# Four PSUM banks of a state-space mixer's output, divided by channels in place of sequences

## The chip, the core and the metric

The kernel runs on one core of one Trainium2 chip. The metric is device time in microseconds (us) of one execution. A core has five engines that run at the same time, each through its own instruction stream in order: TensorE (PE in the rows; its weight loads are PEld), VectorE (DVE), ScalarE (ACT), GpSimd (POOL) and SyncE (SP), which here only issues DMAs. They meet at semaphores: an instruction waits until a counter has reached a value, and another raises the counter when it has finished. TensorE writes its results to PSUM, which has eight banks of 128 partitions x 512 float32.

## What is computed

16 sequences of 128 tokens go through an embedding, a state-space mixer (512 inner channels, 16 states) with a residual, and then a top-2 mixture of 8 experts. The change touches only the scan of the mixer and the sum over its states:

```
dt = softplus(einsum('blr,dr->bld', dt, W_dt) + b_dt)
A = -exp(A_log)
deltaA = exp(dt[..., None] * A)
deltaBu = dt[..., None] * Bm[:, :, None, :] * xconv[..., None]
_, h = associative_scan(combine, (deltaA, deltaBu), axis=1)   # h = deltaA * h_before + deltaBu
y = einsum('bldn,bln->bld', h, Cm) + xconv * Dskip
y = y * silu(z)
out = einsum('bld,od->blo', y, W_out)
return out + residual
```

After it come a LayerNorm, the router and the experts: h = h + ffn(layernorm(h)).

## The kernel before

The 16 sequences are worked in NG = 4 groups of GT = 4. The 512 channels lie on the 128 partitions in ND = 4 blocks d, and the free dimension of a tile is 4 sequences x 128 tokens = 512. For each group g there are STEP_TILES = 64 tiles, one for each state n and block d, in the order u = 64 g + 4 n + d; v is the tile's number within its group. Every engine walks the same sequence of 256 slots; in each slot it does its share of one tile and, at slots given by tables of numbers (YT_AT, GATE_AT, MIX_FROM, ...), a piece of other work of the group before.

One tile takes this way:

- ACT, `with_b` (L676): multiplies the turned inputs of a state by B, 8 tiles ahead (W_LEAD).
- PE, `turn_back` (L1229): four 128x128 transposes into one of three banks `dbt_ps`, 3 tiles ahead (DSL). It waits for `wT_ready` and for the scan that used the bank three tiles before.
- ACT, `decay_of` (L682): exp(dt A), 4 tiles ahead (DECAY_LEAD).
- DVE, `scan_of` (L927): the scan over the tokens of four sequences.
- POOL, `product` (L497): h times C into one of GSL = 5 buffers `g_buf`. Before tile u it waits for scan u and for `g_used` to reach u - 4, so for the `y_add` of tile u - 5.
- PE, `y_add` (L1242): four transposes that add the product into PSUM, Y_LAG = 2 tiles behind. So the sum over the 16 states is taken in PSUM.

The sum y of a group stays in banks 0 to 3, `y_ps`, over all 64 tiles. Bank j holds sequence j, all four channel blocks side by side, so each `y_add` writes a quarter of each of the four banks, and no bank is complete before the last `y_add` of the group. Then `y_out` copies the banks to SBUF: at slot v = EVAC_AT = 2 of the next group ACT copies banks 0 and 1 (L687) behind its `with_b` and `decay_of` of that slot, and DVE copies banks 2 and 3 (L932) behind its scan. The first `y_add` of the next group (tile v = 0, in PE's slot v = 2) waits for all four copies (`y01_out`, `y23_out`), since it starts to overwrite the banks. PE works in order, so `turn_back` of the next slot stands behind it.

What follows of the group before, in the slots of the next: `turn_y` (L1262) turns y back for one block d at v = 4, 6, 8, 10, `gated` (L937) on DVE multiplies by silu(z) at v = 6, 8, 10, 12 and frees the bank for the next `turn_y`; `mix` (matmuls with W_out, in the helper at L1145) has 10 parts from v = 14 and 10 from v = 28; then norm, router logits, and for the next group `next_dtu` (L515, POOL), `turn_inputs` (L1220, PE) and `dtuT_copy` (L667, ACT) at v = 41 to 58. After the last group the same steps run one after another, with nothing beside them.

## Time and profile before

| | us |
|---|---|
| median of 3 runs (933.18 to 935.1) | 934.22 |
| the profiled execution | 933.45 |
| its span | 931.5 |
| PE busy in the span | 746.3 (80%) |
| ACT busy | 563.1 (60%) |
| DVE busy | 557.0 (60%) |
| POOL busy | 520.8 (56%) |
| mean granted TensorE clock | 0.917 |

The scans run from 194.0 to 555.2 us of the span; 187 us lie ahead of them (embedding, input projection, convolution, step sizes), and behind them the end of the mixer (to 595 us), the router and its lists (to 628 us) and the experts (to 931.5 us). In the rows a start is in us from the span's start; a number behind "x" counts instructions merged into a row; a bracket at the end says how long the engine sat idle just before, and whose end it had waited for. The granted clock is a share of full speed: 1.00 is 2.4 GHz, 0.50 is 1.2 GHz.

### The profile page before, as it was taken

The numbers are of one execution on the slowest core, as the hardware profiler recorded it, in microseconds if no ns is written. First come the engines' busy times: TensorE is split into PE (matmuls) and PEld (weight loads), VectorE is DVE, ScalarE is ACT, GpSimd is POOL, SyncE is SP. The second block draws the span as 40 slices with busy tenths as digits, with TensorE's granted clock in tenths as the row PEclk, the third lists the DMA queues.
The fourth block names the chain that finished last, engine by engine and source line by source line (L and its number), as shares of the span: only waits on it lengthen the run. The fifth ranks groups of instructions, "written<-read, shape, count | busy, mean of one in ns | idle before, by whom it ended". The sixth has DMA issues, their size and how long they took to land.

```text
span 931.5 us, 15296 instructions
## 1 busy us (share of the span) xinstructions
PE 746.3 (80%) x4818; PEld 633.2 (68%) x4819; DVE 557.0 (60%) x924; ACT 563.1 (60%) x845; POOL 520.8 (56%) x434
## 2 busy tenths in 40 slices
PE   0787796078887998799879986348999999999993
PEld 0333342067676887688768874348999999999992
DVE  2838683579978997899789982462333333333331
ACT  0256856489988898889888970005444444444430
POOL 4405255569997999799979990001333333333331
PEclk9987987589998999999989996779999999999997
DMA  6110000101111113411441330606422222222223
GB/s 127 25 22 1 1 2 1 32 25 57 47 46 43 49 47 136 131 51 47 136 121 51 102 113 1 182 13 199 127 34 36 43 34 34 34 39 40 34 28 107
DMA packets 45868, 55.85 MB, mean 60 GB/s; under 512 B 15408, under 2 KB 33328, under 8 KB 45664
## 3 DMA queue, kind: packets, MB, share of 16 engines
q1 hardware_dynamic: 37568, 42.97, 15.2%
q0 software_dynamic: 8256, 12.33, 8.2%
q8 instruction: 24, 0.39, 0.2%
q14 instruction: 20, 0.16, 0.1%
HBM read 45.71 MB, written 11.67 MB: 62 GB/s over the span
## 4 chain that ended last, share of the span: by engine, by line
PE 55%; ACT 20%; DVE 11%; POOL 6%; issue 5%; DMA 1%; SPq 1%; POOLq 0%; DVEq 0%; ACTq 0%
PE bank L1145 40%; ACT arena L676 8%; ACT arena L682 7%; PE bank L1229 7%; PE bank L1242 5%; DVE hT L927 2%; DVE arena L858 2%; POOL arena L462 1%; PE bank L1351 1%; DVE h_own L927 1%; POOL rstdg L449 1%; PE bank L1262 1%; DMA router_sb<-in_router 1%; SPq L322 1%; DVE arena L937 1%
## 5 line engine op out<-in xcount | busy, mean ns | idle before, releaser
L676 ACT ACTIVATE arena<-arena 128x512 f32<-128x512 f32 x256 | 181.4, 711 | 33.2 <-PE bank L1229 31.2
L682 ACT ACTIVATE arena<-arena 128x508 f32<-128x508 f32 x256 | 179.9, 706 | 11.1 <-DVE arena L908 11.1
L1229 PE MATMUL bank<-ident,arena 128*128 128x128 f32 x1024 | 161.4, 282 | 21.3 <-ACT arena L676 10.9
L927 DVE TENSOR_TENSOR_SCAN hT<-arena,bank 128x512 f32<-128x512 f32 x128 | 152.2, 1207 | 16.3 <-PE bank L1229 7.9
L546 POOL DMA_INDIRECT sums<-yt,to_u x39 | 61.9, 1588 | 174.2 <-DVE from_u L1097 85.9
L1229 PEld LDWEIGHTS bank<-ident,arena 128*128 128x128 f32 x1024 | 122.6, 145 | 44.1 <-ACT arena L676 23.5
L1145 PEld LDWEIGHTS bank<-xT,arena 128*128 128x128 f32 x1248 | 146.9, 194 | 7.2 <-ACT arena L748 3.4
L1145 PE MATMUL bank<-xT,arena 128*128 128x128 f32 x1248 | 147.4, 277 | 4.7 <-ACT xT L743 4.7
L1104 DVE TENSOR_TENSOR bank<-bank,b1T 128x512 f32<-128x512 f32 x78 | 54.6, 700 | 82.4 <-PE bank L1145 82.4
L748 ACT ACTIVATE arena<-arena 128x2048 f32 x39 | 74.5, 1910 | 37.4 <-SPq L406 29.8
L927 DVE TENSOR_TENSOR_SCAN h_own<-arena,bank 128x512 f32<-128x512 f32 x64 | 77.4, 1209 | 7.3 <-ACT arena L682 3.2
L1116 DVE TENSOR_TENSOR yt<-bank,h_res 128x256 f32<-128x256 f32 x39 | 16.6, 425 | 107.2 <-PE bank L1145 107.2
L927 DVE TENSOR_TENSOR_SCAN arena<-arena,bank 128x512 f32<-128x512 f32 x64 | 77.2, 1207 | 5.7 <-ACT arena L682 4.6
L1145 PE MATMUL bank<-arena 128*128 128x256 f32 (+3 forms) x224 | 67.7, 432 | 14.8 <-DVE arena L1084 10.0
L1145 PE MATMUL bank<-arena,hT 128*128 x320 | 72.5, 380 | 1.1 <-DVE yt L1118 1.1
L1242 PE MATMUL bank<-ident,arena 128*128 128x128 f32 x408 | 63.8, 280 | 11.0 <-ACT arena L687 7.4
L534 POOL DMA_INDIRECT xt<-expert_in,from_u x39 | 38.7, 993 | 59.2 <-DVE from_u L1097 47.9
L1145 PE MATMUL bank<-arena,hact 128*128 x304 | 68.8, 379 | 0.0
L756 ACT ACTIVATE hT<-bank 128x512 f32<-128x512 f32 x40 | 23.9, 597 | 72.3 <-DVE bank L1104 72.3
L497 POOL TENSOR_TENSOR arena<-hT,c_bc 128x512 f32<-128x512 f32 x51 | 65.4, 1293 | 1.8 <-DVE hT L927 0.9
L756 ACT ACTIVATE hact<-bank 128x512 f32<-128x512 f32 x38 | 22.7, 597 | 70.3 <-DVE bank L1104 70.3
L1145 PEld LDWEIGHTS bank<-arena,hT 128*128 128x128 f32 x320 | 59.2, 190 | 8.7 <-issue 1.5
(184 smaller groups left out, 1297.5 us busy)
## 6 DMA issues: line engine op xcount, KB each, us to landing
c_bc<-c_rows SPq DMA_DIRECT2D x64, 256.0 KB, 3.2
arena<-in_w SPq DMA_DIRECT2D x16, 1024.0 KB, 7.0
expert_in<-hact SPq DMA_DIRECT2D x4, 512.0 KB, 4.4
sums<-h_res SPq DMA_DIRECT2D x4, 512.0 KB, 5.3
arena<-in_w_in SPq DMA_DIRECT2D x1, 1024.0 KB, 5.3
h_res<-in_b SPq DMA_DIRECT2D x1, 1024.0 KB, 10.4
xt<-expert_in,from_u POOLq DMA_INDIRECT x39, 2.8
sums<-yt,to_u POOLq DMA_INDIRECT x39, 3.8
```

Of the source, the lines that this page charges most:

```text
L497: nc.gpsimd.tensor_tensor(g_buf[u % GSL], h_buf[u % HSL], c_bc[:, q % CSL, :], ALU.mult).then_inc(s["g_ready"], 1)
L534: nc.gpsimd.indirect_dma_start(out=xt[:, k, :], out_offset=None, in_=x2_dram, in_offset=bass.IndirectOffsetOnAxis(ap=from_u[k][:, :], axis ...
L546: nc.gpsimd.indirect_dma_start(out=sum_dram, out_offset=bass.IndirectOffsetOnAxis(ap=to_u[k][:, :], axis=0), in_=yt[:, k, :], in_offset=No ...
L676: nc.scalar.activation(wT[:, q % WSL, j, :], dtuT[:, g % 2, j, :], ACT.Copy, scale=bT[:, j, q:q + 1]).then_inc(s["wT_ready"], 1)
L682: nc.scalar.activation(seqs(decay[u % ASL])[:, :, 1:L], seqs(dt_sb[:, g, d, :])[:, :, 1:L], ACT.Exp, scale=a_sb[:, d, n:n + 1]).then_inc(s ...
L748: nc.scalar.activation(w1_now[:, k, :, :], w1_sb[:, bass.ds(e, 1), :, :].rearrange("p a k h -> p (a k) h"), ACT.Copy).then_inc(s["w1_moved ...
L756: nc.scalar.activation(hid[k][:, bass.ts(b, BANK)], up_ps[b][:, :], ACT.Gelu_apprx_tanh).then_inc(s["hid_ready"], 1)
L927: nc.vector.tensor_tensor_scan(h_buf[u % HSL], decay[u % ASL], dbt_ps[u % DSL][:, :], 0.0, ALU.mult, ALU.add).then_inc(s["scan_ready"], 1)
L1104: nc.vector.tensor_tensor(up_ps[b][:, :].rearrange("p (k t) -> p k t", t=P), up_ps[b][:, :].rearrange("p (k t) -> p k t", t=P), b1T[:, bas ...
L1145: return nc.tensor.matmul(dst, lhsT, rhs, start=first, stop=last)
L1229: ins = nc.tensor.transpose(dbt_ps[u % DSL][:, bass.ts(j, P)], wT[:, q % WSL, j, bass.ts(d, P)], ident[:, :])
L1242: ins = nc.tensor.matmul(y_ps[j][:, bass.ts(d, P)], g_buf[u % GSL][:, bass.ts(j, P)], ident[:, :], start=(n == 0 and d == 0), stop=(n == N ...
```

## The change

Bank d of `y_ps` now holds channel block d of all four sequences. A `y_add` writes its four transposes side by side into one bank, and the bank of block d is complete with the `y_add` of the group's tile 60 + d. The copies are divided in the same way and no longer rearrange: ACT copies banks 0 and 2 at v = 1 and 3, DVE banks 1 and 3 at v = 2 and 4 (EVAC_AT is now a list). Each copy waits only for its own bank's last `y_add`; each of the first four `y_add`s of the next group waits only for its own bank's copy, and `turn_y` of block d only for the copy of block d. Y_LAG goes from 2 to 3, so `y_add` of tile u stands in PE's slot u + 3. `add_skip` follows the new layout. Nothing else is changed; the number of instructions stays the same.

```diff
-    Y_LAG = 2
+    Y_LAG = 3
-    EVAC_AT = 2
+    EVAC_AT = [1, 2, 3, 4]
...
-            def y_out(g, j):
-                act.wait_ge(s["g_used"], (g + 1) * STEP_TILES)
-                nc.scalar.activation(y_turned[:, :, j, :], y_ps[j][:, :].rearrange("p (d t) -> p d t", t=P),
-                                     ACT.Copy).then_inc(s["y01_out"], 1)
+            def y_out(g, d):
+                act.wait_ge(s["g_used"], (g + 1) * STEP_TILES - ND + d + 1)
+                nc.scalar.activation(turn_sb[:, d, :], y_ps[d][:, :], ACT.Copy).then_inc(s["y_even_out"], 1)
...
-                    if g > 0 and v == EVAC_AT:
-                        y_out(g - 1, 0)
-                        y_out(g - 1, 1)
+                    if g > 0 and v in EVAC_AT[0::2]:
+                        y_out(g - 1, EVAC_AT.index(v))
...
             y_out(NG - 1, 0)
-            y_out(NG - 1, 1)
+            y_out(NG - 1, 2)
...
-            def y_out(g, j):
-                dve.wait_ge(s["g_used"], (g + 1) * STEP_TILES)
-                nc.vector.tensor_copy(y_turned[:, :, j, :], y_ps[j][:, :].rearrange("p (d t) -> p d t", t=P)
-                                      ).then_inc(s["y23_out"], 1)
+            def y_out(g, d):
+                dve.wait_ge(s["g_used"], (g + 1) * STEP_TILES - ND + d + 1)
+                nc.vector.tensor_copy(turn_sb[:, d, :], y_ps[d][:, :]).then_inc(s["y_odd_out"], 1)
...
-                    if g > 0 and v == EVAC_AT:
-                        y_out(g - 1, 2)
-                        y_out(g - 1, 3)
+                    if g > 0 and v in EVAC_AT[1::2]:
+                        y_out(g - 1, EVAC_AT.index(v))
...
-            y_out(NG - 1, 2)
+            y_out(NG - 1, 1)
             y_out(NG - 1, 3)
...
-                if n == 0 and d == 0 and g > 0:
-                    pe.wait_ge(s["y01_out"], g * GT // 2)
-                    pe.wait_ge(s["y23_out"], g * GT // 2)
+                if n == 0 and g > 0:
+                    pe.wait_ge(s["y_odd_out" if d % 2 else "y_even_out"], (g - 1) * (ND // 2) + d // 2 + 1)
                 pe.wait_ge(s["g_ready"], u + 1)
                 for j in range(GT):
-                    ins = nc.tensor.matmul(y_ps[j][:, bass.ts(d, P)], g_buf[u % GSL][:, bass.ts(j, P)], ident[:, :],
-                                           start=(n == 0 and d == 0), stop=(n == NS - 1 and d == ND - 1),
+                    ins = nc.tensor.matmul(y_ps[d][:, bass.ts(j, P)], g_buf[u % GSL][:, bass.ts(j, P)], ident[:, :],
+                                           start=(n == 0 and j == 0), stop=(n == NS - 1 and j == GT - 1),
                                            is_transpose=True, skip_group_check=True)
...
             def turn_y(g, d):
+                pe.wait_ge(s["y_odd_out" if d % 2 else "y_even_out"], g * (ND // 2) + d // 2 + 1)
                 if d == 0:
-                    pe.wait_ge(s["y01_out"], g * GT // 2 + GT // 2)
-                    pe.wait_ge(s["y23_out"], g * GT // 2 + GT // 2)
                     pe.wait_ge(s["dtuT_ready"], (min(g + 1, NG - 1) + 1) * GT)
```

PE at the change from group 0 to group 1, before: the rows of slots v = 2 and 3. Banks 4 to 6 are `dbt_ps`, and xt, yt, g_own and two places in arena are the five product buffers.

```order
L1229 MATMUL bank4<-ident,arena 128x128 [waits scan_ready,wT_ready]
L1229 MATMUL bank4<-ident,arena 128x128 x3
L1242 MATMUL bank0<-ident,g_own 128x128 [waits g_ready,y23_out,y01_out]
L1242 MATMUL bank1<-ident,g_own 128x128
L1242 MATMUL bank2<-ident,g_own 128x128
L1242 MATMUL bank3<-ident,g_own 128x128
L1229 MATMUL bank5<-ident,arena 128x128 [waits scan_ready,wT_ready]
```

PE after the change: slots v = 3, 4 and 5 (L1225 is `turn_back`, L1237 `y_add`, L1256 `turn_y`).

```order
L1225 MATMUL bank5<-ident,arena 128x128 [waits scan_ready,wT_ready]
L1225 MATMUL bank5<-ident,arena 128x128 x3
L1237 MATMUL bank0<-ident,g_own 128x128 [waits g_ready,y_even_out]
L1237 MATMUL bank0<-ident,g_own 128x128 x3
L1225 MATMUL bank6<-ident,arena 128x128 [waits scan_ready,wT_ready]
L1225 MATMUL bank6<-ident,arena 128x128 x3
L1237 MATMUL bank1<-ident,xt 128x128 [waits g_ready,y_odd_out]
L1237 MATMUL bank1<-ident,xt 128x128 x3
L1256 MATMUL bank7<-ident,arena 128x128 [waits dtuT_ready,y_even_out]
L1256 MATMUL bank7<-ident,arena 128x128 x3
L1225 MATMUL bank4<-ident,arena 128x128 [waits scan_ready,wT_ready]
L1237 MATMUL bank2<-ident,yt 128x128 [waits g_ready,y_even_out]
```

The tile that waits for a copy has moved one slot on, from behind the `turn_back` into bank 4 to behind that into bank 5, and the one wait for all copies has become one for each bank.

ACT at the same place, before: slots v = 2 and 3, with the two copies behind the `decay_of` (L682) of slot 2.

```order
L676 ACTIVATE arena<-arena 128x512
L682 ACTIVATE arena<-arena 128x4x127 [waits scan_ready]
L687 ACTIVATE arena<-bank0 128x4x128 [waits g_used]
L687 ACTIVATE arena<-bank1 128x4x128 [waits g_used]
L676 ACTIVATE arena<-arena 128x512
L682 ACTIVATE arena<-arena 128x4x127 [waits scan_ready]
L676 ACTIVATE arena<-arena 128x512 [waits dbt_ready]
```

ACT after the change: slots v = 1, 2 and 3, and the `with_b` of slot 4.

```order
L682 ACTIVATE arena<-arena 128x4x127 [waits scan_ready]
L687 ACTIVATE arena<-bank0 128x512 [waits g_used]
L676 ACTIVATE arena<-arena 128x512
L682 ACTIVATE arena<-arena 128x4x127 [waits scan_ready]
L676 ACTIVATE arena<-arena 128x512
L682 ACTIVATE arena<-arena 128x4x127 [waits scan_ready]
L687 ACTIVATE arena<-bank2 128x512 [waits g_used]
L676 ACTIVATE arena<-arena 128x512 [waits dbt_ready]
```

The first copy now stands two instructions of ACT earlier, the second two later, and the order of `with_b` and `decay_of` among themselves is the same.

## Rows read from the trace of the kernel before

**Rows 1.** Busy time by stretch: start:end, length, busy of each engine, PEclk, DMA share, GB/s

```profile
282.70:286.30 3.60, 0.00 (x0) 0.00 (x0) 3.60 (x5) 3.60 (x8) 2.08 (x3) 0.81 0.02 5
286.30:291.50 5.20, 5.18 (x25) 5.18 (x26) 1.78 (x2) 2.66 (x5) 3.47 (x3) 0.50 0.24 50
330.00:345.00 15.00, 14.77 (x124) 13.87 (x123) 13.67 (x17) 14.52 (x24) 14.77 (x14) 1.00 0.14 44
```

**Rows 2.** PE in order of time, group 0 to group 1, slot v = 2: start, length

```profile
282.02 0.60 PE L1229 MATMUL bank<-ident,arena 128*128 128x128 f32 x4
286.32 1.11 PE L1242 MATMUL bank<-ident,g_own 128*128 128x128 f32 x4 [3.70 <-ACT arena L687]
```

**Rows 3.** ACT in order of time at the same place, slots v = 2 to 4

```profile
284.61 0.70 ACT L682 ACTIVATE arena<-arena 128x508 f32<-128x508 f32 x1
285.22 1.05 ACT L687 ACTIVATE arena<-bank 128x512 f32<-128x512 f32 x2
...
290.03 0.72 ACT L676 ACTIVATE arena<-arena 128x512 f32<-128x512 f32 x1 [2.54 <-PE bank L1229]
```

**Rows 4.** DVE in order of time at the same place, slots v = 2 to 7

```profile
280.46 1.22 DVE L927 TENSOR_TENSOR_SCAN arena<-arena,bank 128x512 f32<-128x512 f32 x1
282.22 1.29 DVE L932 COPY arena<-bank 128x512 f32<-128x512 f32 x2 [0.54 <-PE bank L1242]
...
284.55 2.31 DVE L927 TENSOR_TENSOR_SCAN hT<-arena,bank 128x512 f32<-128x512 f32 x2
288.38 1.22 DVE L927 TENSOR_TENSOR_SCAN arena<-arena,bank 128x512 f32<-128x512 f32 x1 [1.52 <-ACT arena L682]
291.74 0.69 DVE L937 TENSOR_TENSOR arena<-arena,bank 128x512 f32<-128x512 f32 x1 [2.14 <-PE bank L1262]
292.35 1.21 DVE L927 TENSOR_TENSOR_SCAN h_own<-arena,bank 128x512 f32<-128x512 f32 x1
```

**Rows 5.** ACT in order of time: the copies of the second and third boundary

```profile
379.66 1.05 ACT L687 ACTIVATE arena<-bank 128x512 f32<-128x512 f32 x2
...
473.23 1.05 ACT L687 ACTIVATE arena<-bank 128x512 f32<-128x512 f32 x2
```

**Rows 6.** DVE in order of time: the scan of v = 7 behind these two

```profile
385.75 1.21 DVE L927 TENSOR_TENSOR_SCAN h_own<-arena,bank 128x512 f32<-128x512 f32 x1
...
480.30 1.21 DVE L927 TENSOR_TENSOR_SCAN h_own<-arena,bank 128x512 f32<-128x512 f32 x1
```

**Rows 7.** Groups by line and form: busy, mean ns, idle before and its releasers

```profile
L1229 PE MATMUL bank<-ident,arena 128*128 128x128 f32 x1024 | 161.4, 282 | 21.3 <-ACT arena L676 10.9 <-DVE hT L927 6.5 <-DVE h_own L927 1.5
...
L1242 PE MATMUL bank<-ident,arena 128*128 128x128 f32 x408 | 63.8, 280 | 11.0 <-ACT arena L687 7.4 <-POOL arena L497 3.1
...
L1242 PE MATMUL bank<-ident,g_own 128*128 128x128 f32 x204 | 32.8, 286 | 7.2 <-ACT arena L687 3.7 <-POOL g_own L497 3.3
```

**Rows 8.** PE in order of time behind the last group

```profile
557.61 0.81 PE L1242 MATMUL bank<-ident,xt 128*128 128x128 f32 x4 [0.56 <-POOL xt L497]
559.85 1.08 PE L1262 MATMUL bank<-ident,arena 128*128 128x128 f32 x4 [1.43 <-ACT arena L687]
```

**Rows 9.** ACT in order of time at the same place

```profile
558.46 1.08 ACT L687 ACTIVATE arena<-bank 128x512 f32<-128x512 f32 x2 [6.50 <-PE bank L1242]
```

**Rows 10.** POOL in order of time: the product of tile 69, and that of tile 124

```profile
287.58 1.27 POOL L497 TENSOR_TENSOR g_own<-hT,c_bc 128x512 f32<-128x512 f32 x1 [0.36 <-PE bank L1242]
...
368.98 1.29 POOL L497 TENSOR_TENSOR g_own<-hT,c_bc 128x512 f32<-128x512 f32 x1
```

**Rows 11.** PE in order of time: the y_add of tile 120, in slot 122

```profile
367.95 0.60 PE L1242 MATMUL bank<-ident,xt 128*128 128x128 f32 x4
```

**Rows 12.** The chain of work that ended last, in order of time: start, us, what

```profile
285.31 0.96 ACT arena L687 x2
...
286.32 1.11 PE bank L1242 x4
...
295.25 1.14 DVE hT L927
```

More of the change, by code:

```diff
@@ L1250, in add_skip @@
                 for j in (2 * half, 2 * half + 1):
-                    nc.tensor.matmul(y_ps[j][:, bass.ts(d, P)], xconv[:, g, d, bass.ts(j, P)], skip_diag[:, d, :],
+                    nc.tensor.matmul(y_ps[d][:, bass.ts(j, P)], xconv[:, g, d, bass.ts(j, P)], skip_diag[:, d, :],
                                      start=False, stop=False, skip_group_check=True)
             def turn_y(g, d):
+                pe.wait_ge(s["y_odd_out" if d % 2 else "y_even_out"], g * (ND // 2) + d // 2 + 1)
                 if d == 0:
-                    pe.wait_ge(s["y01_out"], g * GT // 2 + GT // 2)
-                    pe.wait_ge(s["y23_out"], g * GT // 2 + GT // 2)
                     pe.wait_ge(s["dtuT_ready"], (min(g + 1, NG - 1) + 1) * GT)
```

2 lines of the change are left out of this document (1 added, 1 removed).

## Prediction

> **What bounds the kernel now.** I read the table of the engines first: PE is the busiest (80% of the span), but no engine is full, so the question is what waits where. The change touches only the scan phase (194 to 555 us) and the few steps behind it. The chain of waits comes second: through this phase it runs in turn over ACT, POOL, DVE and PE. At the change from one group to the next it reads: ACT's two copies of y, then PE's `y_add`, and only at 295.25 back to DVE [rows 12]. So the copy is on the path, and the question is how much of the time up to 295 hangs on it. Third, the engines in order of time around the first boundary. PE finishes the `turn_back` of slot 2 at 282.62, and its next `y_add` starts at 286.32, after 3.70 us of waiting for ACT's copies [rows 2]. ACT is not idle then: it works without a gap (3.60 of 3.60 us [rows 1]) and reaches the copies only at 285.22, behind the `decay_of` of slot 2 [rows 3]. ACT is late because it had four extra copies for the next inputs just before.
>
> The stall is followed by a second loss. In the 5.20 us after it the granted clock is 0.50 (1.2 GHz), and 25 matmuls take 5.18 us, or 0.207 each; where the clock is 1.00, 124 take 14.77 us, 0.119 each [rows 1]. The two together hold up DVE, which gets its next `turn_back` late and its first `turn_y` late: it idles 1.52 and 2.14 us before its operations at 288.38 and 291.74 [rows 4]. The first is put down to ACT, but the `decay_of` of that tile ended at 285.31 [rows 3], and it is PE's `turn_back` of slot 3, behind the stalled `y_add`, that the scan waits for. ACT too waits 2.54 us for PE [rows 3]. From the scan of v = 7, at 292.35 [rows 4], DVE runs on without a wait until the mixing starts, and then PE sets the pace (14.77 of 15 us busy [rows 1]). So I take the start of that scan as the measure of a boundary: what it gains is kept, as all later work hangs on it in the same order.
>
> **The boundary after the change, step by step.** ACT: the first copy stands two instructions earlier. ACT's instructions follow one another every 0.61 us there (284.61 to 285.22 [rows 3]), so it starts at 285.22 - 1.22 = 284.00. A pair takes 1.05 us [rows 3] and costs ACT 0.96 [rows 12], so one ends after 0.57 us, at 284.57, and delays what follows by 0.48. `decay_of` of slot 2 then starts at 285.09 and that of slot 3 at 286.31, each 0.70 us long. The second copy starts at 286.92 and ends at 287.49. DVE: the scan of v = 2 runs from 280.46 to 281.68, and the copy of bank 1 follows at once instead of at 282.22, since its `y_add` stands two slots before the last; two copies take 1.29 us [rows 4], so I count 0.61 for one. Two scans without a wait take 2.31 us, that is, one starts 1.11 behind the other [rows 4]. That gives scans at 282.29 and 283.40, the copy of bank 3 at 284.51, scans at 285.12 and 286.23, `gated` at 287.34, and the scan of v = 7 at 287.95. Their `decay_of`s are done at 285.79 and 287.01, so ACT does not hold them. With 1.22 for a scan, as where they wait for ACT, it would be at 288.4. I take 288.15 between the two.
>
> PE: the `y_add` that starts the new group now stands in slot 3, waits for the copy that ends at 284.57 and goes at about 284.6, not 286.32; of the next three those of banks 1 and 3 find the copy done (at 282.4 and 285.2), and that of bank 2 comes some 0.4 us early for the copy that ends at 287.49. No wait on PE there is as long as 1 us. The `turn_back` behind each is what DVE needs, and it is early. The first `turn_y`, in slot 4, ends by 286.6, ahead of the `gated` at 287.34. So the 1.52 and 2.14 us on DVE go, and what sets the pace is DVE's own scans.
>
> From the start of the copies to the scan of v = 7 it took 292.35 - 285.22 = 7.13 us at the first boundary [rows 3, 4], 385.75 - 379.66 = 6.09 at the second and 480.30 - 473.23 = 7.07 at the third [rows 5, 6]; after the change I expect 288.15 - 285.22 = 2.93. Gains: 4.20 + 3.16 + 4.14 = 11.5 us. From both sides: with DVE at 1.11 or at 1.22 for a scan, 0.2 more or 0.25 less at each.
>
> **Behind the last group.** The last `y_add` ends at 558.42 [rows 8], ACT's two copies end at 559.54 [rows 9], and `turn_y` starts at 559.85 [rows 8]. Now the copy of bank 0 is done before the last `y_add` (its tile is three products earlier), so `turn_y` follows at 558.46: 1.4 us gained. `gated` must wait for DVE's copy of bank 3, which starts at 558.46 and takes 0.69 [rows 4], and is done before `turn_y` is. From both sides: nothing, if these steps turn round on DVE, and some 2 us more, if the clock stays up (four `turn_y` of 1.08 [rows 8] against 0.60 [rows 2]).
>
> **What costs nothing.** Four transposes into one bank instead of four: `turn_back` does that already, and its matmuls take 282 ns against 280 and 286 for `y_add` [rows 7]. Here a rule of the Trainium skill speaks to the layout: its page "Perfetto Trace Analysis", section Matmuls, wants independent groups of matmuls to rotate through the banks, so that the copy of one overlaps the next group's work. By it the new layout is the right one, since only now is a bank complete while others are still being filled; the layout before rotated within a tile and finished all four together. That changes no term of the sum.
>
> The third slot of lag: a `y_add` stands one slot later, so PE has one fewer in each group's first slots and the same number overall. Its three left-over `y_add`s run while POOL still makes the last products (PE waits 0.56 us before the last [rows 8], and three such waits lie ahead of it), so they are hidden. The lag can also take waits away: PE waited 3.1 + 3.3 us for products in two of the forms [rows 7]; four waits of about 0.5 us, 1.5 of it in these forms, belong to the end and stay. The rest, 4.9 us, is between nothing and all on the path; I take nothing, as in the first group, where most of it lies, POOL is behind and PE's wait holds nobody up.
>
> **Sum.** 11.5 + 1.4 = 12.9 us. The profiled execution took 933.45, so it would take 920.5; the median of the runs is 0.77 higher, so I predict 934.22 - 12.9 = 921.3 us.
>
> **Rivals.** (A) *The clock still falls at each boundary.* Then PE does its 25 matmuls there at 0.207 instead of 0.119 us, 2.2 us a boundary [rows 1], and all of that lands on DVE: 3 x 2.2 = 6.6, so 927.9 us. For it: ACT remains what PE waits for, and small idle times remain. Against: the clock is 1.00 in busy stretches and is lost only in and behind the 3.70 us without a matmul [rows 1, 2], and no such gap is left. The Trainium skill ("TensorE: Matmul & The Clock Gate", section What's actually happening) has the clock reduced by default and released by sustained activity; by that rule the closed gap keeps it, and the rows agree as far as they go (0.50 behind the gap).
>
> (B) *The lag frees more than I count.* If the 4.9 us above were all on the path, 916.4 us. For it: the chain passes over POOL and PE in the slots from 41 on. Against: POOL itself is full there, so an earlier PE gains nothing.
>
> (C) *Slower: the lag eats the buffer.* POOL may write product u only when `y_add` u - 5 is done, and that now stands in slot u - 2, a slot later. The wait exists: 0.36 us at 287.58 [rows 10], there through the stall. The narrowest place I found is tile 124: POOL starts at 368.98 [rows 10], and the `y_add` that will stand where tile 120's stands now ends at 368.55 [rows 11], 0.43 us ahead. If PE falls behind POOL by more than this 0.43 us, POOL waits in every slot in which PE has a third piece of work, 20 mixing slots in each of three groups. At 0.36 us each that is 60 x 0.36 = 21.6 us more, so 942.9 us. Against: POOL needs 1.24 us a tile and PE with the mixing 1.3, so POOL does not outrun it by much, and a late product has three tiles before its scan buffer is wanted.
>
> (D) *No change.* The engines' work between boundaries, not the stall, sets the time, and what is gained is lost in PE's full stretch from v = 14: 934.2 us. Against: DVE's work leads into that stretch without a wait, so PE begins it earlier.
>
> **Chances.** Forecast 0.70, A 0.16, B 0.07, C 0.04, D 0.03. The forecast's own range is 918.5 to 923.5 (0.75 either way at the boundaries; 1.4 less or 2 more behind the last group). The range that should hold the time 8 times in 10 reaches to B and A: 916.4 to 928.0. About 0.2% is what a measurement of this kernel can tell from no change. Faster by more than that: 0.93 (forecast, A, B); within: 0.03 (D); slower: 0.04 (C).
>
> **What the profile after would show.** Right: PE's idle time before `y_add` for ACT's copy falls from 3.7 us to under 0.6 at three places; the clock is 1.00 in the ten us behind each; DVE has no gap before the scan of v = 6 or the first `gated`; from the start of ACT's first copy (1.2 us earlier than now) to the scan of v = 7 it is 4.1 us, not 7.1; `turn_y` behind the last group starts at once behind the last `y_add`. Wrong: a clock of 0.50 there (A); POOL waiting for PE's `y_add` in many slots (C); a gain at v = 7 that is gone at v = 40 (D).

## The result, and the profile after

| | before | after |
|---|---|---|
| median, the two kernels run in turn (4 executions each) | 933.7 us (929.28 to 935.1) | 919.99 us (917.26 to 920.42) |
| the profiled execution | 933.45 | 920.42 |
| its span | 931.5 | 918.5 |
| PE busy in the span | 746.3 | 741.5 |
| mean granted TensorE clock | 0.917 | 0.921 |

The ratio of the times is 0.9861, with a 95% interval of 0.9824 to 0.9898: 13.7 us of the medians, 13.0 us of the two profiled spans. The 921.3 us forecast lies 1.3 us above the measured median.

Where those 13.0 us come from can be read by cutting both spans at the same instructions. P is the stretch around each change of group, from PE's `turn_inputs` in slot 51 to the first `gated` behind the boundary (of the kernel before, 263.49 in the row quoted further below to 291.74 [rows 4] is 28.25). Q is the stretch from that `gated` to the next `turn_inputs`, E that from the last boundary's first `gated` to the start of the last `y_add`, and the tail is the stretch from that start to the first matmul of the last mixing.

| us | P, three boundaries | sum of P | Q, two | E | tail | span |
|---|---|---|---|---|---|---|
| before | 28.25, 27.17, 28.32 | 83.74 | 66.24, 66.22 | 77.92 | 9.79 | 931.5 |
| after | 24.93, 24.56, 23.71 | 73.20 | 66.21, 66.20 | 78.25 | 6.81 | 918.5 |

The boundaries give 10.54 us, the tail 2.98, E costs 0.33; Q gives 0.05 and the stretch between the first scan and the first `turn_inputs` 0.03. What lies ahead of the first scan gave 0.47, the mixing and normalizing behind the last group cost 0.41 and the router and the experts 0.39. The change does not touch these last three, and in the profiles of kernels that are alike there they range over 3.2, 0.6 and 1.3 us. The sum is 12.94, and the two spans differ by 13.0 when each is rounded.

First the stretch that answers to [rows 1]: the windows behind the first boundary and behind the `turn_inputs` ahead of it, and the end of the last group. The columns are those of [rows 1].

```profile
284.00:292.00 8.00, 6.89 (x58) 6.24 (x59) 8.00 (x10) 8.00 (x15) 7.23 (x6) 1.00 0.11 35
262.90:268.10 5.20, 5.11 (x24) 5.12 (x25) 2.61 (x3) 3.11 (x6) 5.20 (x6) 0.50 0.15 54
544.00:582.00 38.00, 23.54 (x92) 18.12 (x92) 8.15 (x19) 3.45 (x6) 4.66 (x7) 0.79 0.12 37
```

Behind the boundary, where the clock was 0.50 [rows 1], it is 1.00 now (and 1.00 behind the two later ones, from 375 to 385 and from 464 to 475 us), and DVE and ACT are busy all of the 8 us: nothing waits for PE any more. But behind `turn_inputs` the clock is 0.50. PE in order of time shows both places, and the end (start, length, and the idle time just before with what ended it):

```profile
262.99 1.11 PE L1216 MATMUL bank<-ident,arena 128*128 128x128 f32 x4 [3.64 <-POOL arena L515]
...
285.31 0.66 PE L1237 MATMUL bank<-ident,g_own 128*128 128x128 f32 x4 [0.46 <-ACT arena L687]
286.67 0.60 PE L1256 MATMUL bank<-ident,arena 128*128 128x128 f32 x4
288.23 0.66 PE L1237 MATMUL bank<-ident,yt 128*128 128x128 f32 x4 [0.43 <-ACT arena L687]
...
354.13 1.09 PE L1216 MATMUL bank<-ident,arena 128*128 128x128 f32 x4 [2.50 <-POOL arena L515]
...
444.89 0.66 PE L1216 MATMUL bank<-ident,arena 128*128 128x128 f32 x4 [2.49 <-POOL arena L515]
...
546.85 0.66 PE L1237 MATMUL bank<-ident,xt 128*128 128x128 f32 x4 [0.57 <-POOL xt L497]
547.35 0.60 PE L1256 MATMUL bank<-ident,arena 128*128 128x128 f32 x4
548.98 0.63 PE L1256 MATMUL bank<-ident,arena 128*128 128x128 f32 x4 [1.03 <-DVE arena L934]
```

L1225 is `turn_back` now, L1237 `y_add`, L1216 `turn_inputs` and L1256 `turn_y`. The 3.70 us before `y_add` [rows 2] have become 0.46 and, two `y_add`s on, 0.43. The first `turn_y` stands at 286.67, ahead of the `gated` that needs it (287.92, below). At the end `turn_y` follows the last `y_add` without a wait, and its four transposes take 0.60 us, not 1.08 [rows 8]: there the clock is up.

DVE in order of time at the same place and at the two later boundaries (L930 is its copy of a bank, L925 the scan, L934 `gated`):

```profile
282.28 0.67 DVE L930 COPY arena<-bank 128x512 f32<-128x512 f32 x1
...
285.10 0.67 DVE L930 COPY arena<-bank 128x512 f32<-128x512 f32 x1
...
287.92 0.67 DVE L934 TENSOR_TENSOR arena<-arena,bank 128x512 f32<-128x512 f32 x1
288.50 1.22 DVE L925 TENSOR_TENSOR_SCAN h_own<-arena,bank 128x512 f32<-128x512 f32 x1
...
378.69 0.66 DVE L934 TENSOR_TENSOR arena<-arena,bank 128x512 f32<-128x512 f32 x1
379.27 1.21 DVE L925 TENSOR_TENSOR_SCAN h_own<-arena,bank 128x512 f32<-128x512 f32 x1
...
468.60 0.66 DVE L934 TENSOR_TENSOR arena<-arena,bank 128x512 f32<-128x512 f32 x1
469.18 1.21 DVE L925 TENSOR_TENSOR_SCAN h_own<-arena,bank 128x512 f32<-128x512 f32 x1
```

ACT's first copy at each of the three:

```profile
284.68 0.58 ACT L687 ACTIVATE arena<-bank 128x512 f32<-128x512 f32 x1
...
375.45 0.57 ACT L687 ACTIVATE arena<-bank 128x512 f32<-128x512 f32 x1
...
465.36 0.58 ACT L687 ACTIVATE arena<-bank 128x512 f32<-128x512 f32 x1
```

From ACT's first copy to the scan of v = 7 it is 288.50 - 284.68 = 3.82 us, and 3.82 at the two others, and there is no gap on DVE in between. PE's two waits for ACT's copies are 0.47 and 0.43 us at the second boundary and 0.47 and 0.44 at the third. The groups by line and form, which answer to [rows 7]:

```profile
L1225 PE MATMUL bank<-ident,arena 128*128 128x128 f32 x1024 | 160.8, 281 | 25.4 <-ACT arena L676 13.0 <-DVE hT L925 8.0 <-DVE h_own L925 2.3
...
L1237 PE MATMUL bank<-ident,arena 128*128 128x128 f32 x408 | 61.9, 275 | 1.8 <-ACT arena L687 0.9 <-POOL arena L497 0.9
```

`y_add` in this form waited 11.0 us in all [rows 7] and waits 1.8 now; the wait for ACT's copy fell from 7.4 to 0.9. `turn_back` waits more than before (25.4 against 21.3 us), but Q has not grown.

### The profile page after: what moved, and what is told of

It reads as the page before. It is cut to its first block, busy times and chain, and to the rows that moved or that the text cites. A ratio compares the mean times of both kernels' runs of the same rounds, so it can differ in the third digit from the quotient of the medians.

```text
span 918.5 us, 15317 instructions
## 1 busy us (share of the span) xinstructions
PE 741.5 (81%) x4818; PEld 628.5 (68%) x4819; DVE 556.2 (61%) x924; ACT 562.0 (61%) x845; POOL 521.0 (57%) x434
## 4 chain that ended last, share of the span: by engine, by line
PE 56%; ACT 18%; DVE 11%; POOL 6%; issue 5%; DMA 1%; SPq 1%; POOLq 0%; DVEq 0%; ACTq 0%
PE bank L1141 41%; ACT arena L676 7%; PE bank L1225 7%; ACT arena L682 6%; PE bank L1237 5%; DVE arena L856 2%; DVE hT L925 2%; POOL arena L462 1%; PE bank L1345 1%; DVE h_own L925 1%; POOL rstdg L449 1%; PE bank L1246 1%; SPq L322 1%; DVE arena L934 1%; DMA router_sb<-in_router 1%
## 5 line engine op out<-in xcount | busy, mean ns | idle before, releaser
L682 ACT ACTIVATE arena<-arena 128x508 f32<-128x508 f32 x256 | 180.1, 706 | 11.1 <-DVE arena L906 11.1
L1225 PE MATMUL bank<-ident,arena 128*128 128x128 f32 x1024 | 160.8, 281 | 25.4 <-ACT arena L676 13.0
L925 DVE TENSOR_TENSOR_SCAN hT<-arena,bank 128x512 f32<-128x512 f32 x128 | 152.5, 1207 | 16.1 <-PE bank L1225 6.5
L1225 PEld LDWEIGHTS bank<-ident,arena 128*128 128x128 f32 x1024 | 120.8, 144 | 50.5 <-ACT arena L676 24.9
L925 DVE TENSOR_TENSOR_SCAN h_own<-arena,bank 128x512 f32<-128x512 f32 x64 | 77.3, 1208 | 9.2 <-PE bank L1225 3.9
L925 DVE TENSOR_TENSOR_SCAN arena<-arena,bank 128x512 f32<-128x512 f32 x64 | 77.2, 1207 | 1.0 <-POOL arena L497 0.7
L1237 PE MATMUL bank<-ident,arena 128*128 128x128 f32 x408 | 61.9, 275 | 1.8 <-ACT arena L687 0.9
```

Of the source, the lines that this page charges most:

```text
L682: nc.scalar.activation(seqs(decay[u % ASL])[:, :, 1:L], seqs(dt_sb[:, g, d, :])[:, :, 1:L], ACT.Exp, scale=a_sb[:, d, n:n + 1]).then_inc(s ...
L925: nc.vector.tensor_tensor_scan(h_buf[u % HSL], decay[u % ASL], dbt_ps[u % DSL][:, :], 0.0, ALU.mult, ALU.add).then_inc(s["scan_ready"], 1)
L1225: ins = nc.tensor.transpose(dbt_ps[u % DSL][:, bass.ts(j, P)], wT[:, q % WSL, j, bass.ts(d, P)], ident[:, :])
L1237: ins = nc.tensor.matmul(y_ps[d][:, bass.ts(j, P)], g_buf[u % GSL][:, bass.ts(j, P)], ident[:, :], start=(n == 0 and j == 0), stop=(n == N ...
```

## The experiments

No kernel below leaves a part of the computation out. "Fills" are added transposes of the identity into a bank of PSUM that nobody reads at the time; they give PE work in a wait and change nothing else. Unless said otherwise the edit is made to the changed kernel. The question was which of three things the 13 us are: the banks (each complete and copied early), the third slot of lag, or the clock that is kept.

### Each half alone

**The banks without the lag.**

```diff
-    Y_LAG = 3
+    Y_LAG = 2
```

> The changed kernel with Y_LAG back at 2: the banks by channel alone. Theory T (the gain is the stall at the three group boundaries and the half clock behind it, both removed because each bank is copied when complete; the third slot of lag only loosens it): the first y_add of a group stands in slot 2 again and waits about 2.0 us for ACT's first copy, the second copy is met by a y_add in slot 4; from ACT's copy place (one slot after the first copy) to the scan of v = 7 about 3.6 us in place of the 2.6 of the changed kernel, 3 us more in all; the half clock at turn_inputs of groups 0 and 1, which the lag brought, goes, 1.9 us back. Span about 919.6 against 918.5. Rival R (the lag does it, the banks matter little): no better than the kernel before but for the end of the mixer, span about 928.5.

**The lag without the banks** (to the kernel before):

```diff
-    Y_LAG = 2
+    Y_LAG = 3
```

> The kernel before with Y_LAG = 3: the lag alone, banks by sequence, all four copies at v = 2. Theory T: PE's turn_back of slot 3 gets ahead of the wait, which shrinks from 3.7 to about 2.1 us; if the clock then holds, from the copies to the scan of v = 7 about 4.1 us in place of 7.1, so 3.0 + 2.0 + 3.0 = 8 us gained at the boundaries and 2 us lost at turn_inputs of groups 0 and 1 (half clock behind one long idle time); span about 925.5; if the clock still falls, about 929. Nothing is gained behind the last group. Rival R: the lag brings nearly all, span about 920.

Measured: 926.28 us and 927.03 us, ratios to before of 0.9915 [0.9896, 0.9935] and 0.9933 [0.9909, 0.9958].

| us | P | sum of P | Q | E | tail | span |
|---|---|---|---|---|---|---|
| banks, lag 2 | 25.63, 25.71, 25.82 | 77.16 | 66.23, 66.22 | 77.90 | 8.48 | 923.7 |
| old banks, lag 3 | 25.95, 25.28, 26.21 | 77.44 | 66.23, 66.19 | 78.27 | 9.18 | 925.1 |

Either half gives about half. Of the seven executions of the second kernel two took 931.78 and 932.17 us, at a mean clock of 0.913 and 0.914 against 0.923 to 0.927 in the others, so its half is the less certain one. PE in order of time at the first boundary, banks with lag 2:

```profile
283.69 0.78 PE L1237 MATMUL bank<-ident,g_own 128*128 128x128 f32 x4 [2.00 <-ACT arena L687]
284.26 1.06 PE L1225 MATMUL bank<-ident,arena 128*128 128x128 f32 x4
```

The wait for ACT is shorter than before (2.00 against 3.70 us) but still there, since with lag 2 the `y_add` stands a slot ahead of where ACT's copy can be done, and the clock falls behind it. Old banks with lag 3:

```profile
285.51 1.09 PE L1229 MATMUL bank<-ident,arena 128*128 128x128 f32 x4 [2.60 <-DVE h_own L927]
```

and DVE there:

```profile
282.95 1.29 DVE L932 COPY arena<-bank 128x512 f32<-128x512 f32 x2 [1.42 <-PE bank L1242]
284.16 1.21 DVE L927 TENSOR_TENSOR_SCAN h_own<-arena,bank 128x512 f32<-128x512 f32 x1
```

Here `y_add` waits for nothing, but `turn_back` waits 2.60 us for a DVE scan, which stands behind the two copies that DVE makes in a row, and these it can only begin when the last `y_add` of the group, a slot later now, is done (1.42 us of waiting). The wait moved from one engine to another. So my first expectation (the lag is nearly free, and the banks bring nearly all, a span of 919.6) fell, and so did the second's rival. The second's own number, 925.5 if the clock holds, is met by the span of 925.1, but by luck: the clock does fall behind the 2.60 us (1.09 us for four transposes), and part of the gain is 0.6 us of tail that was not expected. With the copies where they are, at v = 1 to 4, only the two edits together leave no wait at the boundary that costs the clock.

### What the clock costs, and what the stall costs

To the kernel before, fills into the stall at each boundary:

```diff
                 if n == 0 and d == 0 and g > 0:
+                    pe.wait_ge(s["dtuT_ready"], g * GT + GT)
+                    for k in range(32):
+                        nc.tensor.transpose(o_ps[:, bass.ts(k % GT, P)], ident[:, :], ident[:, :])
                     pe.wait_ge(s["y01_out"], g * GT // 2)
```

> The kernel before, with 32 transposes of the identity into the idle bank 7 ahead of the first y_add of groups 1 to 3, so that PE works through most of its 3.7 us stall. It computes the same. It prices the clock apart from the stall. Theory T: the stall stays, the clock stays at 1.00 behind it, and each boundary gets back some 2 us of its 7.1, 6.1 and 7.1: span about 926. If the half clock costs nothing there: 931.5.

Measured: 928.65 us, ratio 0.9935 [0.991, 0.9961]; span 927.0; P 25.67, 25.68, 25.67. PE at the first boundary:

```profile
283.09 3.66 PE L1240 MATMUL bank<-ident 128*128 128x128 f32 x32
286.97 0.66 PE L1245 MATMUL bank<-ident,g_own 128*128 128x128 f32 x4 [0.22 <-ACT arena L687]
287.46 0.60 PE L1229 MATMUL bank<-ident,arena 128*128 128x128 f32 x4
```

The `y_add` starts no earlier, but behind it four transposes take 0.60 us. P falls from 28.25, 27.17 and 28.32 by 2.58, 1.49 and 2.65, or 6.7 us in all: half clock, 6.5 of it behind ACT's copies and 0.2 ahead of them, at `turn_inputs`. The rest, from 25.67 to the 23.70 that the boundary takes when neither stall nor half clock is left (below), is the stall itself: 1.97 us at each, 5.9 in all.

The same from the other side: banks with lag 2, and 16 fills ahead of the first `y_add` of groups 1 to 3.

```diff
-    Y_LAG = 3
+    Y_LAG = 2
...
+            def fill(n, bank):
+                for k in range(n):
+                    nc.tensor.transpose(bank[:, bass.ts(k % GT, P)], ident[:, :], ident[:, :])
...
+                if n == 0 and d == 0 and g > 0:
+                    pe.wait_ge(s["dtuT_ready"], g * GT + GT)
+                    fill(16, o_ps)
```

> The changed kernel with Y_LAG = 2 and 16 transposes of the identity into the idle bank 7 ahead of the first y_add of groups 1 to 3, in its 2.0 us wait. It computes the same. With lag 2 and no fill the stretch from turn_inputs to the first gated took 25.7 us, against 23.7 for lag 3 with the clock kept. Theory T: about 1 us of these 2.0 is clock, so 24.7 us; span about 920.5. If the third slot of lag is worth its gain by the wait alone: 25.7 us.

Measured: 922.82 us, ratio 0.9892 [0.9858, 0.9926]; span 921.1; P 25.16, 25.15, 25.16. PE at the first boundary:

```profile
284.50 0.66 PE L1244 MATMUL bank<-ident,g_own 128*128 128x128 f32 x4 [0.26 <-ACT arena L687]
...
287.43 0.66 PE L1244 MATMUL bank<-ident,yt 128*128 128x128 f32 x4 [0.96 <-ACT arena L687]
```

I had expected 24.7. Of the 2.0 us between lag 2 (25.7) and a boundary without a loss (23.7), the clock is some 0.55 and the waits are 1.45: there is a second one, 0.96 us for the copy of bank 2. In this kernel the wait matters more than the clock; in the one before it was the other way round.

### The third slot of lag, or an earlier copy

If the lag only gives ACT's copy time, an earlier copy should do as well. First with lag 3, then with lag 2:

```diff
-    EVAC_AT = [1, 2, 3, 4]
+    EVAC_AT = [0, 1, 2, 3]
```

> The changed kernel with the copies at v = 0 to 3 in place of 1 to 4: each bank is complete by then with a lag of 3 (its last y_add stands in slot d - 1). Theory T: the two waits of PE of 0.46 and 0.43 us for ACT's copies at each boundary go, but DVE's own scans set the pace, so 0 to 0.4 us gained a boundary: span 917.3 to 918.5. Rival: DVE or ACT now waits for the y_add and hands the wait on, span above 918.5.

Measured: 920.84 us, ratio 0.9858 [0.983, 0.9887]; span 919.7; P 24.02, 23.98, 23.97. No better than the changed kernel: `y_add` no longer waits for ACT's copies, but at the first boundary PE now waits 0.89 us for a DVE scan, and P is some 0.3 us above the 23.7 that the later copies allow where the clock is kept.

```diff
-    Y_LAG = 3
+    Y_LAG = 2
...
-    EVAC_AT = [1, 2, 3, 4]
+    EVAC_AT = [0, 1, 2, 3]
```

> The changed kernel with Y_LAG = 2 and the copies at v = 0 to 3. With lag 2 and copies at 1 to 4 the first y_add waited 2.0 us and the half clock followed. Theory T: a copy one slot earlier cuts the wait to about 0.8 us, the clock holds at the boundary, and with lag 2 it holds at turn_inputs too: 23.9 us from turn_inputs to the first gated at all three, span about 917 (916.5 to 919, with some clock loss behind the last group). Rival: a lag of 3 is needed to keep the clock, span above 921.

Measured: 919.71 us, ratio 0.9846 [0.9829, 0.9862]; span 918.3; P 25.19, 24.81, 23.92; E 77.90. PE at the `turn_inputs` ahead of the first boundary, and at the boundary:

```profile
262.41 1.12 PE L1216 MATMUL bank<-ident,arena 128*128 128x128 f32 x4 [1.79 <-POOL arena L515]
...
283.55 0.65 PE L1237 MATMUL bank<-ident,g_own 128*128 128x128 f32 x4 [0.47 <-ACT arena L687]
```

With the copies a slot earlier, lag 2 has the short wait that lag 3 had with the later ones (0.47 against 0.46 us), the clock is kept, and the time is that of the changed kernel within the intervals. So the third slot is one way of several to let the copy end in time. I had expected that lag 2 would also keep the clock at `turn_inputs`; it doesn't: P is 25.19 and 24.81 at the first two, and the transposes there take 1.12 us.

### The loss at turn_inputs

The changed kernel's P differs between its three boundaries, 24.93, 24.56 and 23.71, though the boundary itself takes 3.82 us at all three. Before, PE had two waits ahead of the first `turn_inputs`, split by a `y_add`:

```profile
261.04 0.66 PE L1242 MATMUL bank<-ident,g_own 128*128 128x128 f32 x4 [1.37 <-POOL g_own L497]
...
263.49 0.66 PE L1220 MATMUL bank<-ident,arena 128*128 128x128 f32 x4 [1.79 <-POOL arena L515]
```

With the lag that `y_add` stands a slot later, and the two waits are one, of 3.64 us. But the clock fell there before, too, only later:

```profile
264.42 1.04 PE L1242 MATMUL bank<-ident,xt 128*128 128x128 f32 x4
```

What a fall costs shows in the distance from `turn_inputs` to ACT's first copy. Before, it is 21.73, 21.69 and 21.86 us, against 21.69 at all three in the kernel with the fills in its stall, where the clock is 1.00 here: the falls at the first and the third cost 0.04 and 0.17. In the changed kernel, where the copy stands 1.22 us earlier, it is 21.69, 21.32 and 20.47 us, and 20.46 with the fills of the kernel with all waits filled (below): the half clock that is there from the first transpose on costs 1.2 and 0.9. To see whether the clock behind it is all of the difference, 20 fills ahead of the first `turn_inputs` of each group, and ahead of its wait:

```diff
-                pe.wait_ge(s["dtu_ready"], g * ND + ND)
                 if j > 0:
+                    pe.wait_ge(s["dtu_ready"], g * ND + ND)
                     pe.wait_ge(s["dtuT_ready"], g * GT + j)
                 else:
                     pe.wait_ge(s["logits_read"], g)
+                    for k in range(20):
+                        nc.tensor.transpose(o_ps[:, bass.ts(k % GT, P)], ident[:, :], ident[:, :])
+                    pe.wait_ge(s["dtu_ready"], g * ND + ND)
```

> The changed kernel with 20 transposes of the identity into the idle bank 7 ahead of PE's wait for next_dtu at slot 51 of each group. It computes the same. The changed kernel needs 24.9, 24.6 and 23.7 us from turn_inputs to the first gated behind the boundary, and shows the half clock behind turn_inputs in the first two. Theory T (that clock loss, brought by the third slot of lag, is the whole difference): 23.7 us at all three, 2.1 us gained, span about 916.4. Rival: the difference has another cause (POOL's products wait for PE), span about 918.5.

Measured, from the real transposes behind the fills: P 23.71, 23.70, 23.70, as expected; PE there:

```profile
260.66 2.35 PE L1216 MATMUL bank<-ident 128*128 128x128 f32 x20
264.47 0.66 PE L1219 MATMUL bank<-ident,arena 128*128 128x128 f32 x4 [1.46 <-POOL arena L515]
```

The half clock is all of it: 73.20 - 71.11 = 2.1 us. But the median is 920.41, ratio 0.9853 [0.9833, 0.9872], no better than without the fills, and the expected 916.4 was missed. The profile says where that execution lost them again. Its first scan starts at 195.1 us and not at 193.6, 1.5 us that no edit touches, and the clock is down at its last `y_add` and the `turn_y` behind it:

```profile
546.28 1.12 PE L1240 MATMUL bank<-ident,xt 128*128 128x128 f32 x4 [0.47 <-POOL xt L497]
547.18 1.06 PE L1259 MATMUL bank<-ident,arena 128*128 128x128 f32 x4
```

So the tail takes 8.62 us, not 6.81. The clock at two places moved from one execution to the next, or the fills moved it. The changed kernel, unedited, once more:

> The changed kernel once more, nothing edited. Three executions of other kernels lost the clock at turn_inputs with a lag of 2 or kept it with a lag of 3, and the steps behind the last group took 6.8 or 8.6 us in kernels that are alike there. Theory V (what the clock does behind a wait of 1.8 to 3.6 us differs from execution to execution): from turn_inputs to the first gated each value lies between 23.7 and 25 us but not the 24.93, 24.56, 23.71 of the first execution; the last y_add to the first mix 6.8 to 8.6; the stretch from gated to the next turn_inputs again 66.2. Theory L (the third slot of lag loses it by its own arrangement): again 24.9, 24.6, 23.7.

Measured: 919.04 us, ratio 0.9856 [0.9821, 0.989]; span 915.8; P 23.74, 24.58, 23.74. Its windows at the same stretch behind `turn_inputs`, and its PE:

```profile
261.30:266.50 5.20, 5.05 (x31) 5.05 (x32) 2.69 (x4) 3.92 (x7) 5.20 (x6) 0.67 0.15 54
```

```profile
261.45 0.66 PE L1216 MATMUL bank<-ident,arena 128*128 128x128 f32 x4 [3.63 <-POOL arena L515]
...
262.38 1.00 PE L1237 MATMUL bank<-ident,g_own 128*128 128x128 f32 x4
```

The same kernel, the same wait (3.63 against 3.64 us), and the transposes start at 0.66 us, not 1.11; the clock falls only a microsecond later, and P is 23.74. So the loss is not bound to the lag: whether it comes at a given boundary differs from one execution to the next. With lag 2 it comes too (2.2 us in the kernel with the earlier copy, above), and it stays away both with lag 2 (banks alone, 20.46 us from `turn_inputs` to the copy at all three) and with lag 3 (copies at v = 0 to 3). What decides it stays open; no run here tells.

### Behind the last group

```diff
-                act.wait_ge(s["g_used"], (g + 1) * STEP_TILES - ND + d + 1)
+                act.wait_ge(s["g_used"], (g + 1) * STEP_TILES - (0 if g == NG - 1 else ND - d - 1))
```

the same on DVE, and for the last group `turn_y` waits for all four copies, as before:

```diff
+                if g == NG - 1 and d == 0:
+                    pe.wait_ge(s["y_odd_out"], NG * (ND // 2))
+                    pe.wait_ge(s["y_even_out"], NG * (ND // 2))
```

> The changed kernel with the old rule behind the last group alone: all four copies wait for the last y_add, and the first turn_y waits for all of them. Between the last y_add and the first mix the kernel before takes 9.8 us, the changed one 6.8. Theory T: 1.4 of these 3.0 us are the two copies of ACT out of the way, the rest is the clock, which falls in the wait for them; both come back here: about 9.5 us, span about 921.3. Rival: only the copies count, and the clock stays up: 8.2 us, span 919.9.

Measured: 924.73 us, ratio 0.9903 [0.9883, 0.9923]; span 922.8; P 24.94, 24.55, 23.70, as in the changed kernel; tail 9.81, as before (9.79). PE:

```profile
549.61 1.11 PE L1259 MATMUL bank<-ident,arena 128*128 128x128 f32 x4 [1.38 <-DVE arena L930]
```

So the tail's whole gain hangs on the banks that are copied while the group is still being added. It has two parts. With the clock down in both (9.81 here, 8.62 with the fills at `turn_inputs`) the layout is 1.2 us, or 1.3 by the other two such kernels (8.48, 8.56); the rest, 8.62 - 6.81 = 1.8 us, is the clock, which may stay up where PE's wait of 1.38 us is gone. It stays up in the other kernels with the new layout (6.80, 6.99, 7.00).

### One more slot of lag

```diff
-    Y_LAG = 3
+    Y_LAG = 4
```

> The changed kernel with Y_LAG = 4 and the same five product buffers, so that POOL's product u waits for a y_add that stands in slot u - 1. It tests the price of rival C of the prediction. Theory T: the wait binds where PE sets the pace (mixing), but the scan buffers leave room, so POOL only enters its own full stretch (slots 39 to 51) about one slot later: some 1.3 us a group, span about 922. Rival C as priced: 0.36 us in each of 60 slots, span about 940.

Measured: 925.01 us, ratio 0.9899 [0.9868, 0.9931]; span 923.6; P 24.65, 24.60, 25.46; Q 66.69, 66.66; E 79.58. This is rival C's mechanism, POOL waiting for the `y_add` that frees its buffer. POOL in order of time, lag 4:

```profile
530.76 1.27 POOL L497 TENSOR_TENSOR yt<-hT,c_bc 128x512 f32<-128x512 f32 x1 [0.92 <-PE bank L1237]
532.53 1.28 POOL L497 TENSOR_TENSOR arena<-arena,c_bc 128x512 f32<-128x512 f32 x1 [0.49 <-PE bank L1237]
```

and at the same place in the changed kernel:

```profile
528.96 1.28 POOL L497 TENSOR_TENSOR arena<-arena,c_bc 128x512 f32<-128x512 f32 x1 [0.21 <-PE bank L1237]
530.73 1.28 POOL L497 TENSOR_TENSOR arena<-h_own,c_bc 128x512 f32<-128x512 f32 x1 [0.48 <-PE bank L1237]
```

Before, POOL waits once in this part of the last group:

```profile
542.71 1.28 POOL L497 TENSOR_TENSOR g_own<-hT,c_bc 128x512 f32<-128x512 f32 x1 [0.35 <-PE bank L1242]
```

So it waits 0.35 us in E with lag 2 and 0.21 + 0.48 = 0.69 with lag 3, and from there on every product of the group stands 0.34 us later behind the first `gated` than before. That is the price of lag 3, the 0.33 of E (78.25 to 78.27 in every profile here with lag 3, 77.89 to 77.92 in every one with lag 2). At lag 4 it is 0.5 at each Q and 1.7 at E; of the 5 us that this kernel takes more than the changed one, 1.75 are the clock in its tail (8.56 against 6.81). In all POOL waits 1.5 us for PE before, 3.0 us in the changed kernel (8 times) and 4.6 at lag 4 (9 times), not 0.36 us in 60 slots.

### With the idle stretches filled

Last, whether the clock that is still lost can be had. The changed kernel with 20 fills ahead of the first `turn_inputs` of each group and more behind the last group: 5 ahead of each later `turn_y`, 5 and 28 ahead of the two halves of the mixing, 28 and 4 ahead of the two halves of the turn, 4 ahead of the logits. Its core:

```diff
+            def fill(n, bank):
+                for k in range(n):
+                    nc.tensor.transpose(bank[:, bass.ts(k % GT, P)], ident[:, :], ident[:, :])
...
+            idle_ps = dbt_ps[0]
...
+                if d > 0:
+                    fill(5, idle_ps)
...
+                fill(28 if half else 5, idle_ps)
...
+                fill(4 if half else 28, idle_ps)
...
+            fill(4, idle_ps)
```

> The changed kernel with idle PE time filled by transposes of the identity into banks that nobody uses: 20 at slot 51 of each group (as before), and behind the last group 5 ahead of each turn_y and of the first mix, 28 in each of the two waits of 4 us for the norm, 4 ahead of the later turns and logits. It computes the same; a version meant to beat both kernels. Theory T (these steps pay for the half clock, not for the waits alone): 23.7 us at all three, last y_add to first mix 6.7, first mix to the first max of the router 24 in place of 28.7; span about 911.5. If the fills only get in the way behind the last group: above 918.

And the kernel before with the same fills, and 32 in its stall:

```diff
                 if n == 0 and d == 0 and g > 0:
+                    pe.wait_ge(s["dtuT_ready"], g * GT + GT)
+                    fill(32, o_ps)
```

> The kernel before with the same fills and 32 more in its 3.7 us stall at the group boundaries. It computes the same. What is left between it and the changed kernel with fills is what the new banks and the lag are worth without the clock. Theory T: 25.7 us at all three boundaries against 23.7, last y_add to first mix 8.2 against 6.7, the rest alike: span 7.5 us above the changed kernel with fills, about 919.

| us | P | Q | E | tail | tail to router | span | time | ratio to before |
|---|---|---|---|---|---|---|---|---|
| after, filled | 23.70, 23.70, 23.71 | 66.23, 66.21 | 78.25 | 6.53 | 22.24 | 912.4 | 912.70 | 0.978 [0.9751, 0.9809] |
| before, filled | 25.62, 25.62, 25.62 | 66.45, 66.45 | 77.91 | 8.68 | 22.24 | 920.1 | 921.09 | 0.9873 [0.9838, 0.9907] |

The windows of the filled changed kernel over the last group's end, against 0.79 in the row of the changed kernel above:

```profile
544.00:582.00 38.00, 26.08 (x174) 22.47 (x172) 15.35 (x89) 3.49 (x7) 2.55 (x5) 0.92 0.30 110
```

and PE there, for the waits that are left and the steps that run at full clock:

```profile
551.28 2.00 PE L1141 MATMUL bank<-arena 128*128 128x256 f32 x8 [0.23 <-DVE arena L934]
...
555.70 3.22 PE L1223 MATMUL bank<-ident 128*128 128x128 f32 x28
559.89 1.99 PE L1141 MATMUL bank<-arena 128*128 128x256 f32 x8 [0.97 <-ACT h_res L692]
...
571.12 2.05 PE L1141 MATMUL bank<-router_sb,arena 128*128 128x128 f32 x16 [0.25 <-ACT arena L697]
```

In the changed kernel the logits' 16 matmuls took 3.78 us (at 578.28) and take 2.05 here. This kernel beats both, by 20 us the one before. The pair also says about what the change is worth without the clock. The spans differ by 920.1 - 912.4 = 7.7 us, of it 5.75 at the boundaries, where the clock is 1.00 in both, and 2.15 in the tail. There it is not up in both: before, filled, has no fill in its 1.43 us wait for ACT's copies, and the first two `turn_y` take 1.08 and 0.99 us. Of the 2.15, 1.2 are the layout, as above, and some 0.9 the clock. My estimate for the change without the clock is then 5.75 + 1.2 - 0.33 (E) = 6.6 us. The other 6.4 of the 13 are clock that the kernel before lost and the changed one did not: 6.7 at the boundaries and 1.8 in the tail, less the 2.1 lost at `turn_inputs`.

## Why the prediction held, and where it did not

**The boundary: the mechanism as told.** ACT's copy starts two instructions earlier; PE waits 0.46 and 0.43 us for it (under 0.6 was the bound); the clock is 1.00 in the window from 284 to 292; the first `turn_y` is ahead of `gated`; DVE has no gap. By the prediction's own measure the boundaries gain 12.5 us where 11.5 was forecast: the distance that was to be 2.93 us is 3.82 - 1.22 = 2.60 at all three, since DVE's scans follow one another every 1.11 to 1.14 us, and I had taken the middle between 1.11 and 1.22. Even the low end, 287.95 - 285.22 = 2.73, was 0.13 too long, and the 12.5 lie outside the 0.75 that I allowed either way.

**The page on the layout.** The Trainium skill, "Perfetto Trace Analysis", section Matmuls, wants groups of matmuls to rotate through the banks so that the copy of one overlaps the next group's work. The trace agrees with it in the tail (1.2 us from that alone). At the boundary the layout alone leaves a 2.00 us wait: that the banks are complete early helps only if the copy is also placed, in ACT's own order, ahead of PE's next use.

**"The third slot of lag: nothing" was the step that failed.** It is needed beside the banks: without it the time is 926.28 us, 6 more, unless the copy moves instead (919.71). And it costs 0.33 us of E through POOL's wait, which the sum put at nothing.

**The sum has no term for the clock at `turn_inputs`.** 1.87 us of the boundaries' gain is gone between there and the copies in the profiled execution (10.6 are left of 12.5), and 0.7 in the second profiled execution of the same kernel; fills there bring it back. That the lag makes one wait of 3.64 us of two at the first boundary is shown; that it brings the loss is not, since lag 2 has the loss in one kernel and lag 3 is without it in another. The prediction says that the clock is lost only in and behind the 3.70 us without a matmul. The trace of before has it down behind `turn_inputs` as well (1.04 us for four transposes at 264.42) and behind the last group ([rows 8]); I had looked at it at the boundary alone.

**Behind the last group the size was off.** The 1.4 us were for ACT's copies; with the clock down in both, that part measures 1.2 to 1.3. The profiled execution shows 2.98, since its clock stayed up, which the prediction had as an upper bound and not as its value. Of the seven other profiles with the new layout that leave the last group's end as it is, four have the clock up as well (6.80 to 7.00) and three have not (8.48 to 8.62).

**The sum.** 12.5 - 1.9 + 3.0 - 0.3 (E) - 0.3 (everything else) = 13.0, against 12.9. That the total is so near is luck: the boundaries gave 1.0 more and the tail 1.6 more than forecast, and terms that the sum did not have took 2.5 away.

**The rivals.** A (the clock still falls at each boundary, 927.9) did not come about. Its price of 6.6 us was right (6.5 measured with the fills in the stall), and it is what the banks with lag 2 do (926.28): behind 2.00 us of waiting the transposes take 1.06 us. In the changed kernel the wait is 0.46 and they take 0.66 and less. The page named against it, the Trainium skill's "TensorE: Matmul & The Clock Gate", section What's actually happening, has the clock reduced by default and released by activity. The traces agree in that filling a wait keeps the clock (P 25.67 against 28.25). B (916.4) did not either: Q stayed at 66.2 and E grew, so the waits that the lag took away were on no path. C (942.9) is there in kind, at 0.33 us and not 21.6; POOL waits for PE 8 times and not 60, and even lag 4 adds only 5 us in all. D (934.2) is refuted by Q, 66.24 and 66.21: what is gained at v = 7 is still there at the next `turn_inputs`.

**What the result shows that the runs do not settle.** Which of the small stretches of half clock comes in a given execution (P 24.93 or 23.74, a tail of 6.8 or 8.6) is worth about 3 us of the 920, and what lies ahead of the first scan (192.1 to 195.3 us in the profiles here) another 3. The eight timed executions of the changed kernel lie between 917.26 and 920.42.

## What to carry to other kernels

Lay an accumulator out so that a bank is complete when the innermost loop has passed its part, not when the whole tile is; but then place the copy in the copying engine's queue, and the next use in PE's, so that the wait is short: here the layout alone and the later use alone gave about half each. Count a PE stall twice, once as the wait and once as the half clock behind it: at the three boundaries here 5.9 and 6.5 us. Read the clock behind every wait on the path, and not only behind the one that is being removed. Where no work can fill a gap, transposes into an unused bank can: here they brought another 6.3 us (919.04 to 912.70).

## What the runs showed of the hardware

- The same kernel behind the same wait (3.64 and 3.63 us) starts at 1.11 us for four transposes in one execution and at 0.66 in another, where the clock falls a microsecond later. A wait of 1.79 us was followed by 0.66 in the kernel before, where the clock fell a microsecond later (1.04 at 264.42), and by 1.12 in that with lag 2 and the earlier copies. In the changed kernel the fall at once cost 1.2 us at the first boundary and the one a microsecond later 0.05 (21.69 and 20.51 us from `turn_inputs` to ACT's first copy, against 20.46 with the clock kept).
- Within one execution of the changed kernel a wait of 2.50 us was followed by 1.09 us and one of 2.49 by 0.66. A wait of 2.00 us had 1.06 us behind it in the kernel with lag 2 (P 25.63, 25.71 and 25.82 at its three boundaries).
- In the changed kernel no price of the fills shows: with 20 of them ahead of `turn_inputs`, P is 23.70 to 23.71 at all three boundaries, the lowest of any kernel here, and Q stays at 66.2. In the kernel before, the same 20 cost some 0.2 us at each `turn_inputs` (Q 66.45 against 66.24).
- The half clock behind the last group had a price that the change left alone: from the mixing to the router 28.34 us before and 28.75 after, 22.24 with fills.
